# Mamba-2 and RWKV block on one core: every engine's order laid out as a cycle across block edges, token mixes from scaled copies, constants under two semaphores

## The chip, the cores and the metric

The kernel runs on one core of a Trainium2 chip. The metric is the device time of one execution in microseconds (us). TensorE (PE in the profile) multiplies matrices, VectorE (DVE), ScalarE (ACT) and GpSimd (POOL) compute elementwise, and SyncE (SP) issues the transfers. PEld is TensorE's weight load.

## The reference, cut to what matters

The input is 32 sequences of 256 tokens with 128 channels. After a layer norm there are two branches, and their product is added to the input:

```
xn = layernorm(x)
# branch 1: a state-space scan on layernorm(xn)
z, xs, B, C, dt = split(u @ W_in + b_in);  dt = softplus(dt + dt_bias)
h_t = exp(dt_t * A) * h_(t-1) + (dt_t * xs_t) B_t ;  y_t = h_t C_t + D_skip * xs_t
s = xn + (y * silu(z)) @ W_out + b_out
# branch 2: token mixes
x_prev = xn moved by one token
xr = mu_r * xn + (1 - mu_r) * x_prev ;  xk = mu_k * xn + (1 - mu_k) * x_prev
r = sigmoid(xr @ W_r.T) ;  k = relu(xk @ W_k.T)^2
g = silu(r * (k @ W_v.T))
out = x + s * g
```

## The kernel before

A block is 512 tokens (two sequences, four tiles of 128 tokens); there are 16 blocks. Each engine has its own program, written out by hand: the function `step(s)` holds what the engine does in stage s, and `steps` runs s = 0 to 17, the middle ones in a loop of two stages. Stage s handles three blocks at once: the projections, dt and the mixes of block s (flag `f`), the decay scans and masks of block s-1 (`b`), and the gate, output and residual of block s-2 (`o`); the norm of block s+1 runs ahead of them (`n`). Engines meet at semaphores alone: `wait_ge` holds the engine, and all that stands behind it in its order, until a counter has been reached.

What VectorE does for one block:

- `norm_stats` (L751), `norm_gaps`, `norm_mean`, `norm_deviations` (L770, q_all) and `norm_variances` (L776, L777): the norm. GpSimd then makes `xc` (L664) and, by a power, `rstd` (L670), and ScalarE the normalised `uh` (L512) and `xn` (L519).
- `log1p` (L799 for the first term, L802 for eight more), `dt_value` (L807), `dt_decay` (L813, dt_a), `dt_part` 0 to 3 (L822, L826, L828, L830): the step width dt and its split into bf16 parts.
- `mix` (L835): the two token mixes xk and xr, from `diff` (the difference of each token and the one before, which GpSimd makes at L676 in `difference`) and `xn_t`.
- `scan` (L781) and `mask_head` (L789), once for each of eight heads. TensorE spreads a head's decays over the partitions (`spread`, L258) into one of two PSUM buffers `bcast`; the scan runs there, and the mask is multiplied into `masks`. Every spread waits for the mask two heads earlier.
- `scale_off` (L866, y_off), `add_carry` (L842, y_sum), `gate_first` (L848, yz), `gate_output` (L854, gated_out), `add_residual` (L860) and `multiply_rkv` (L873).

TensorE applies the masks in two calls of `apply_masks` (L288), four heads each; y_sum waits for the second (`y_done`). The decays of the chunks take this path: dt parts, `sums` on TensorE (L371), an exponential on ScalarE (L625), the split on GpSimd (L719 to L725), `transpose_rows` on TensorE (L382), a copy to `decay_rows` on ScalarE (L642), and then the first spread of the block.

SyncE first issues x of block 0, then identity, cols, weights, rows, triangles and selectors (L216 to L222), then x of block 1. All six constants count on one semaphore, `consts_in`, and every engine that reads a constant waits for all six (96).

Of the kernel before, what the change touches and what calls it, by code (L numbers as in the profile page):

```python
# [7 lines left out]
P = 128  # L8
# [8 lines left out]
TILES = 4  # L17
# [31 lines left out]
def build(nc, x, weights, cols, rows, identity, bf16_consts, selectors, out):  # L49
# [4 lines left out]
    with ExitStack() as ctx:  # L54
# [42 lines left out]
        diff = sb("diff", [P, SEQS, SEQ])  # L97
# [44 lines left out]
        consts_in = sem("consts_in")  # L142
# [11 lines left out]
        diff_ready = sem("diff_ready")  # L154
# [82 lines left out]
        def _(pe):  # L237
# [3 lines left out]
            pe.wait_ge(consts_in, 96)  # L241
# [29 lines left out]
            def project_dt(p):  # L271
                mm(front[0][:, 32:64], share_b[:, :], row_parts[:, 0:HEADS].unsqueeze(1).to_broadcast([BIAS_ROWS, TILES, HEADS]),
                   start=True, stop=True, skip_group_check=True)
                for t in range(TILES):
                    last = mm(front[0][:, 32 + t * HEADS:32 + (t + 1) * HEADS], u_t[p][:, t * P:(t + 1) * P],  # L275
                              w_in[:, W_XD + INNER:W_XD + XD], start=False, stop=True, skip_group_check=True)
                last.then_inc(dt_ps, 1)

            def apply_masks(p, c):

                for q in range(SEQS):
                    for a, n in ((0, P), (1, C)):
                        at, to = q * SPAN + a * P, c * 2 * P + q * P + a * C
                        for h in range(4 * c, 4 * c + 4):
                            lane = 32 * (h % 4)
                            for r in range(2):
                                rows = slice(r * C, (r + 1) * C)
                                last = mm(y_ps[r][lane:lane + 32, to:to + n], dtx[p][rows, 2 * q + a, h * HEAD_DIM:(h + 1) * HEAD_DIM],  # L288
                                          masks[rows, h, at:at + n], start=False, stop=True, skip_group_check=True)
                last.then_inc(y_done, 1)  # L290
# [39 lines left out]
            def output(o, p):  # L330
                mm(misc[:, :], share_b[:, :], row_parts[:, HEADS:HEADS + D].unsqueeze(1).to_broadcast([BIAS_ROWS, TILES, D]),
                   start=True, stop=True, skip_group_check=True)
                for t in range(TILES):
# [4 lines left out]
                last.then_inc(out_ps, 1)  # L338
# [48 lines left out]
            def step(s, p, full=False):  # L387
# [9 lines left out]
                if b:  # L397
                    spread(gb, pb, 1)
# [644 lines left out]
```

## Time and profile before

| | us |
|---|---|
| median of 3 runs | 379.57 (378.89 to 380.4) |
| the profiled execution, whole | 378.4 |
| its span, first to last instruction | 376.5 |
| VectorE busy in it | 327.9 (87%) |
| TensorE busy | 319.4 (85%) |
| ScalarE busy | 283.4 (75%) |
| GpSimd busy | 226.2 (60%) |

The profiled execution took 1.9 us more than its span. Busy shares are means over a start, a long middle in which all blocks look alike, and an end, so the middle is read by itself. A row of a timeline gives start, duration, engine, line, operation, and in brackets how long the engine stood before it and what ended that.

### The profile page before, as it was taken

How to read it: one execution, taken by the hardware profiler on the slowest of the kernel's cores; microseconds unless marked ns; L12 is line 12 of the kernel's file. 1: busy time of each engine (PE TensorE's matmuls, PEld its weight loads, DVE VectorE, ACT ScalarE, POOL GpSimd, SP SyncE). 2: the span in 40 equal slices, each digit the busy share in tenths (PEclk: the TensorE clock that was granted, in tenths of full speed). 3: DMA queues.
4: the chain of work that ended last, by engine and by line, in shares of the span. 5: the costliest groups of instructions: out<-in, count | busy, mean ns of one | idle time of the engine just before them, and what ended most of it. 6: DMA issues, size and time to landing. Idle time of an engine off the chain costs nothing.

```text
span 376.5 us, 12510 instructions
## 1 busy us (share of the span) xinstructions
PE 319.4 (85%) x4356; PEld 234.2 (62%) x4356; DVE 327.9 (87%) x816; ACT 283.4 (75%) x657; POOL 226.2 (60%) x302
## 2 busy tenths in 40 slices
PE   0969698999898998899998989899998989898544
PEld 0746475757575766757685757667576757567343
DVE  2443989999999999999999999999999999897961
ACT  2566979888887979789788979798888889775400
POOL 4154765758586775757585866757575867644401
PEclk9987999999999999999999999999999999998965
DMA  7550000100000000000000000000000000001010
GB/s 218 168 173 25 0 4 2 30 1 27 7 2 28 0 28 0 28 2 28 0 0 28 0 28 0 28 0 28 0 28 0 0 28 0 28 1 31 2 30 28
DMA packets 17782, 9.95 MB, mean 26 GB/s; under 512 B 736, under 2 KB 17504, under 8 KB 17760
## 3 DMA queue, kind: packets, MB, share of 16 engines
q1 hardware_dynamic: 17760, 9.66, 8.6%
q8 instruction: 13, 0.21, 0.2%
q14 instruction: 9, 0.07, 0.1%
HBM read 5.46 MB, written 4.19 MB: 26 GB/s over the span
## 4 chain that ended last, share of the span: by engine, by line
PE 59%; issue 14%; ACT 11%; DVE 10%; POOL 3%; DMA 1%; SPq 1%; DVEq 1%; POOLq 0%; ACTq 0%
PE y_ps L288 8%; PE misc L336 8%; PE front L326 5%; PE bcast L258 5%; ACT L629 5%; DVE bcast L781 4%; PE front L436 4%; PE front L275 4%; PE front L344 4%; PE misc L315 3%; PE front L268 3%; PE front L428 3%; DVE masks L789 3%; PE front L303 2%; PE front L296 2%
## 5 line engine op out<-in xcount | busy, mean ns | idle before, releaser
L781 DVE TENSOR_TENSOR_SCAN bcast<-bcast,starts 128x384 f32<-128x384 f32 x128 | 118.9, 952 | 2.9 <-PE bcast L258 2.7
L789 DVE TENSOR_TENSOR masks<-bcast,g_all 128x384 f32<-128x384 f32 x128 | 67.1, 545 | 0.1
L664 POOL TENSOR_TENSOR xc<-x_all,mean 128x512 f32<-128x512 f32 x16 | 16.6, 1040 | 63.0 <-DVE q_all L770 63.0
L258 PE MATMUL bcast<-decay_rows,sel 128*128 128x384 bf16 x128 | 39.6, 330 | 11.3 <-DVE masks L789 8.9
L326 PE MATMUL front<-u_t,w_in 128*128 128x256 f32 x128 | 35.2, 402 | 12.2 <-ACT xn_t L529 12.2
L713 POOL TENSOR_TENSOR dtx<-xs,dt 128x256 f32<-128x256 f32 x64 | 37.4, 617 | 5.2 <-DVE dt L807 5.2
L288 PE MATMUL y_ps<-masks,dtx 64*32 64x128 f32 (+1 forms) x2048 | 34.7, 255 | 3.8 <-DVE masks L789 3.8
L670 POOL TENSOR_TENSOR rstd<-variances,minus_half 128x8 f32<-128x8 f32 x16 | 34.4, 2149 | 5.1 <-DVE variances L777 5.0
L258 PEld LDWEIGHTS bcast<-decay_rows,sel 128*128 128x128 bf16 x128 | 13.5, 106 | 38.4 <-DVE masks L789 23.8
L326 PEld LDWEIGHTS front<-u_t,w_in 128*128 128x128 f32 x128 | 22.9, 199 | 19.9 <-ACT xn_t L529 17.8
L261 PE MATMUL front<-u_t,w_in 128*128 128x512 f32 x64 | 34.6, 626 | 0.0
L288 PEld LDWEIGHTS y_ps<-masks,dtx 64*32 64x32 f32 x2048 | 29.4, 109 | 8.1 <-issue 7.5
L336 PEld LDWEIGHTS misc<-wraw,yz 128*128 128x128 f32 x256 | 32.7, 200 | 0.5
L336 PE MATMUL misc<-wraw,yz 128*128 128x128 f32 x256 | 32.8, 284 | 0.0
L802 DVE SCALAR_TENSOR_TENSOR poly<-poly,dt_exp 128x32 f32<-128x32 f32 x128 | 32.2, 251 | 0.2
L696 POOL TENSOR_TENSOR yz<-y_sum,z_silu 128x512 f32<-128x512 f32 x16 | 20.3, 1268 | 16.3 <-DVE y_sum L842 15.7
L533 ACT ACTIVATE y_ps<-xs_t,colc 128x256 f32<-128x256 f32 x64 | 26.6, 465 | 1.8 <-DVE yz L848 1.8
L676 POOL TENSOR_TENSOR diff<-xn_t 128x512 f32<-128x512 f32 x16 | 16.6, 1039 | 16.2 <-ACT xn_t L529 16.2
L842 DVE TENSOR_TENSOR y_sum<-y_ps,y_off 128x512 f32<-128x512 f32 x16 | 11.1, 691 | 14.5 <-PE y_ps L288 14.5
L645 ACT ACTIVATE dtx_r<-dtx_second 64x512 f32<-64x512 f32 x16 | 10.1, 628 | 17.3 <-POOL dtx_second L735 17.2
L719 POOL TENSOR_TENSOR decay_parts<-decays,zeros 128x80 bf16<-128x80 f32 x16 | 5.6, 353 | 27.5 <-ACT decays L625 27.5
L707 POOL TENSOR_TENSOR x_all<-gated_xn,x_all 128x512 f32 (+1 forms) x16 | 20.5, 1279 | 2.7 <-POOL gated_xn L704 2.4
(132 smaller groups left out, 872.1 us busy)
## 6 DMA issues: line engine op xcount, KB each, us to landing
x_all<-x SPq DMA_DIRECT2D x16, 256.0 KB, 2.7
out<-x_all SPq DMA_DIRECT2D x16, 256.0 KB, 2.2
wraw<-weights SPq DMA_DIRECT2D x1, 644.0 KB, 4.0
sel<-selectors SPq DMA_DIRECT2D x1, 320.0 KB, 4.8
triangles<-bf_consts SPq DMA_DIRECT2D x1, 128.0 KB, 4.1
rowc<-rows SPq DMA_DIRECT2D x1, 76.0 KB, 3.8
eye<-identity SPq DMA_DIRECT2D x1, 64.0 KB, 2.2
colc<-cols SPq DMA_DIRECT2D x1, 6.5 KB, 3.3
```

The source lines that it names most:

```text
L258: mm(bcast[h % 2][:, 0:WIDE], sel_head[:, h, :], decay_rows[p][:, :], start=True, stop=True).then_inc(bcast_ps, 1)
L261: mm(front[2 - c][:, :], w_in[:, W_XD + c * P:W_XD + (c + 1) * P], u_t[p][:, :], start=True, stop=True).then_inc(xst_ps, 1)
L288: last = mm(y_ps[r][lane:lane + 32, to:to + n], dtx[p][rows, 2 * q + a, h * HEAD_DIM:(h + 1) * HEAD_DIM], masks[rows, h, at:at + n], start ...
L326: last = mm(front[2 - c][:, q * SEQ:(q + 1) * SEQ], w_in[:, W_Z + c * P:W_Z + (c + 1) * P], u_t[p][:, q * SEQ:(q + 1) * SEQ].rearrange("p ...
L336: last = mm(misc[:, t * P:(t + 1) * P], yz[:, c, t * P:(t + 1) * P], wraw[:, at:at + D], start=False, stop=True, skip_group_check=True)
L533: last = fn(y_ps[r][:, c * 2 * P:(c + 1) * 2 * P].rearrange("p (q a j) -> p q a j", q=SEQS, a=2), xs_t[p][:, c, :].rearrange("p (q a r j) ...
L670: tt(rstd[:, :, :], variances[:, :, :], minus_half[:, :, :], ALU.pow).then_inc(rstd_ready, 1)
L707: tt(x_b, gated_xn[:, :, :], x_b, ALU.add).then_inc(residual_ready, 1)
L713: last = tt(dtx[p][:, t, :].rearrange("p (h e) -> p h e", h=HEADS), xs[:, t, :].rearrange("p (h e) -> p h e", h=HEADS), dt[:, t, :].unsque ...
L781: v.tensor_tensor_scan(bcast[h % 2][:, 0:WIDE], bcast[h % 2][:, 0:WIDE], starts[:, :, :].rearrange("p q i -> p (q i)"), 0.0, ALU.mult, ALU ...
L789: v.tensor_tensor(masks[:, h, :].rearrange("p (q i) -> p q i", q=SEQS), bcast[h % 2][:, 0:WIDE].rearrange("p (q i) -> p q i", q=SEQS), g_a ...
L802: v.scalar_tensor_tensor(out=q, in0=poly[:, (k + 1) % 2, :, :], scalar=coef[k], in1=e, op0=ALU.add, op1=ALU.mult).then_inc(dt_chain, 1)
```

## The change

The computation stays the same but for the form of the mixes. Four things change.

**Mixes.** GpSimd's difference is gone. ScalarE makes two scaled copies, `ak` = mu_k * xn and `ar` = mu_r * xn (`shares`), and VectorE adds (1 - mu) times the previous token. The factors `mu_rest` are made once at the start.

**Halves.** On TensorE apply_masks, carry, output, project_dt, the V product and the R product are each cut into two tasks, which other tasks may stand between. On ScalarE normalise_u and normalise_x, and on GpSimd dtx, are cut likewise.

**Orders.** The loop is gone. Each engine has a list of tasks for the stages up to 3, a list `step(s)` for s = 3 to 12, written out ten times, and a list for the rest. The list of a stage begins at another task than before, and late tasks of one block stand between early ones of the next. In a full stage VectorE now runs: scan 0; four log1p with the norm's gaps and mean; xk; xr; rkv; dt; y_sum and yz of the block before; dt_a; mask 0; scans 1 and 2; masks 1 and 2 with dt parts 0 and 1; residual; part 2; scan 3, mask 3; variances; part 3; scan 4; gated_out; masks 4 and 5 with scan 5 and the first log1p terms; bn_stats and scans 6 and 7; masks 6 and 7; y_off; and then scan 0 of the next block. New waits (`dtx_ready` before dt, `rstd_ready` before the variances, `final_ready` before gated_out, `skip_done` before xs_t) guard buffers.

**Constants.** The order of issue is cols, weights, identity, rows, triangles, selectors. The first four count on `consts_in` (64), the last two on `late_in`, for which only TensorE waits, ahead of the first product that reads them.

```diff
+        consts_in, late_in = sem("consts_in"), sem("late_in")
...
+            for s in range(3, 13):
                 body(s, s % 2)
-            with eng.Fori(1, (GROUPS - 2) // 2) as k:
-                body(k * 2 + 1, 1, True)
-                body(k * 2 + 2, 0, True)
-            for s in range(GROUPS - 1, GROUPS + 2):
-                body(s, s % 2)
+            after_loop()
 
...
             sp.dma_start(x_all[:, 0:TILES, :], x_tiles[:, 0:TILES, :]).then_inc(x_in[0], 16)
-            sp.dma_start(eye[:, :], identity).then_inc(consts_in, 16)
             sp.dma_start(colc[:, :], cols).then_inc(consts_in, 16)
             sp.dma_start(wraw[:, :], weights).then_inc(consts_in, 16)
+            sp.dma_start(eye[:, :], identity).then_inc(consts_in, 16)
             sp.dma_start(rowc[:, :], rows).then_inc(consts_in, 16)
-            sp.dma_start(triangles[:, :], bf16_consts).then_inc(consts_in, 16)
-            sp.dma_start(sel[:, :], selectors).then_inc(consts_in, 16)
+            sp.dma_start(triangles[:, :], bf16_consts).then_inc(late_in, 16)
+            sp.dma_start(sel[:, :], selectors).then_inc(late_in, 16)
...
@@ -527,6 +895,10 @@
                 after(act, xk_ready, g)
                 after(act, xr_ready, g)
                 fn(xn_t[:, :, 1:SEQ + 1], front[1][:, :].rearrange("p (q t) -> p q t", q=SEQS), ACT.Copy).then_inc(xnt_ready, 1)
+
+            def shares(g, dst, mu, ready, used):
+                after(act, used, g)
+                fn(dst[:, :, :], xn_t[:, :, 1:SEQ + 1], ACT.Copy, scale=colc[:, mu:mu + 1]).then_inc(ready, 1)
...
-            def mix(g, mu, dst, done, used):
-                dve.wait_ge(diff_ready, g + 1)
+            def mix(g, n, part, ready, dst, done, used):
+                dve.wait_ge(ready, g + 1)
                 after(dve, used, g)
-                v.scalar_tensor_tensor(out=dst[:, :, :], in0=diff[:, :, :], scalar=colc[:, mu:mu + 1], in1=xn_t[:, :, 0:SEQ],
+                v.scalar_tensor_tensor(out=dst[:, :, :], in0=xn_t[:, :, 0:SEQ], scalar=mu_rest[:, n:n + 1], in1=part[:, :, :],
                                        op0=ALU.mult, op1=ALU.add).then_inc(done, 1)
...
+            v.tensor_scalar(mu_rest[:, :], colc[:, C_MUR:C_MUR + 2], -1.0, 1.0, ALU.mult, ALU.add)
...
+            def step(s, p):
+                do_rows(s, p)
+                do_xs0(s + 1, 1 - p)
+                do_off1(s, p)
+                do_xs1(s + 1, 1 - p)
+                do_b0(s + 1, 1 - p)
+                do_mA0(s, p)
+                do_mA1(s, p)
+                do_v0(s, p)
+                do_xsT0(s + 1, 1 - p)
...
+            def step(s, p):
+                do_n0(s + 1, 1 - p)
+                do_gout(s - 1, 1 - p)
+                do_m4(s - 1, 1 - p)
+                do_L8(s, p)
...
+            def step(s, p):
+                do_xc(s + 1, 1 - p)
+                do_rstd(s + 1, 1 - p)
+                do_split(s, p)
+                do_resid(s, p)
+                do_dtx1(s, p)
+                do_dtxr(s, p)
+                do_dtx0(s + 1, 1 - p)
+                do_yz2(s + 1, 1 - p)
+                do_gxn(s + 1, 1 - p)
+
```

The order of VectorE about y_sum, in a full stage. Before, the last two masks of a block, its rkv, and the next block's first log1p and bn_stats stand ahead of y_sum:

```order
L789 TENSOR_TENSOR masks<-bcast,g_all 128x384 x2
L873 SCALAR_TENSOR_TENSOR rkv<-r_tanh,misc 128x512
L799 TENSOR_SCALAR poly<-dt_exp 128x32
L751 BN_STATS stats<-x_all 128x6 x4
L842 TENSOR_TENSOR y_sum<-y_ps,y_off 128x512
L781 SCALAR_TENSOR_TENSOR bcast<-bcast,starts 128x384
L802 SCALAR_TENSOR_TENSOR poly<-poly,dt_exp 128x32
L789 TENSOR_TENSOR masks<-bcast,g_all 128x384
L848 TENSOR_TENSOR yz<-y_ps,z_silu 128x4x128
```

After, ten or so instructions from both mixes to dt stand ahead of it:

```order
L1589 SCALAR_TENSOR_TENSOR xk_t<-xn_t,mu_rest,ak 128x512
L1555 SCALAR_TENSOR_TENSOR poly<-poly,dt_exp 128x32
L1589 SCALAR_TENSOR_TENSOR xr_t<-xn_t,mu_rest,ar 128x512
L1555 SCALAR_TENSOR_TENSOR poly<-poly,dt_exp 128x32
L1628 SCALAR_TENSOR_TENSOR rkv<-r_tanh,misc 128x512
L1555 SCALAR_TENSOR_TENSOR poly<-poly,dt_exp 128x32
L1522 SCALAR_TENSOR_TENSOR q_all<-m_gap,q_sum 128x4
L1561 SCALAR_TENSOR_TENSOR dt<-dt_raw,poly 128x32
L1596 TENSOR_TENSOR y_sum<-y_ps,y_off 128x512
L1602 TENSOR_TENSOR yz<-y_ps,z_silu 128x4x128
```

What moved: six instructions lay between the last mask and y_sum (L842, now L1596); now y_off, scan 0, both mixes, rkv and dt stand between them too.

TensorE from the V product to the first spreads of the next block, before:

```order
L476 MATMUL misc<-w_v,k_act 128x128 x4
L326 MATMUL front<-u_t,w_in 128x256 x4
L382 MATMUL front<-triangles,decay_parts 64x64 x12
L288 MATMUL y_ps<-masks,dtx 32x128 x8
L288 MATMUL y_ps<-masks,dtx 32x64 x8
L288 MATMUL y_ps<-masks,dtx 32x128 x8
L288 MATMUL y_ps<-masks,dtx 32x64 x8
```

The same work after, in which L261 is the spread, L264 project_xs, L295 apply_masks, L458 and L469 the V product, L271 the transposes of xs, and L357 project_bc:

```order
L264 MATMUL front<-u_t,w_in 128x512
L261 MATMUL bcast<-decay_rows,sel 128x384
L295 MATMUL y_ps<-masks,dtx 32x128 x8
L295 MATMUL y_ps<-masks,dtx 32x64 x8
L295 MATMUL y_ps<-masks,dtx 32x128 x8
L295 MATMUL y_ps<-masks,dtx 32x64 x8
L458 MATMUL misc<-w_v,k_act 128x128 x2
L271 MATMUL front<-eye,xs_t 128x128 x4
L469 MATMUL misc<-w_v,k_act 128x128 x2
L271 MATMUL front<-eye,xs_t 128x128 x4
L295 MATMUL y_ps<-masks,dtx 32x128 x8
L295 MATMUL y_ps<-masks,dtx 32x64 x8
```

What moved: the masks are applied behind the next block's first spread, the second four heads' behind the V product and the transposes of xs, with which its halves alternate.

VectorE at the start of the program, from its last setup instruction, before:

```order
L912 COPY bias_col<-bias_col 128x1
L799 TENSOR_SCALAR poly<-dt_exp 128x32
L751 BN_STATS stats<-x_all 128x6 x4
L802 SCALAR_TENSOR_TENSOR poly<-poly,dt_exp 128x32 x3
L835 SCALAR_TENSOR_TENSOR xk_t<-diff,colc,xn_t 128x512
L802 SCALAR_TENSOR_TENSOR poly<-poly,dt_exp 128x32
L758 TENSOR_TENSOR m_gap<-stats 128x4
```

After:

```order
L1668 COPY bias_col<-bias_col 128x1
L1503 BN_STATS stats<-x_all 128x6 x4
L1510 TENSOR_TENSOR m_gap<-stats 128x4
L1511 TENSOR_TENSOR q_sum<-stats 128x4
L1516 SCALAR_TENSOR_TENSOR mean<-m_gap,stats 128x4
L1518 TENSOR_TENSOR m_gap<-m_gap 128x4
L1522 SCALAR_TENSOR_TENSOR q_all<-m_gap,q_sum 128x4
L1529 TENSOR_SCALAR variances<-q_all 128x4
L1530 TENSOR_SCALAR variances<-q_all 128x4
L1503 BN_STATS stats<-x_all 128x6
L1552 TENSOR_SCALAR poly<-dt_exp 128x32
```

What moved: the norm of block 1 (L1503 to L1530) stood behind the first dt term of block 0 and among the others; now it stands whole ahead of them.

## Rows read from the trace of the kernel before

**Rows 1.** The page: busy us, share, instructions of each engine.

```profile
PE 319.4 (85%) x4356; PEld 234.2 (62%) x4356; DVE 327.9 (87%) x816; ACT 283.4 (75%) x657; POOL 226.2 (60%) x302
```

**Rows 2.** Windows: length, busy PE, PEld, DVE, ACT, POOL (instructions), clock, DMA, GB/s.

```profile
56.43:327.41 270.98, 247.45 (x3525) 180.85 (x3523) 261.36 (x648) 229.40 (x533) 182.19 (x235) 1.00 0.04 13
327.41:349.43 22.02, 19.15 (x255) 13.31 (x253) 19.43 (x40) 14.91 (x30) 10.04 (x16) 0.92 0.05 15
349.43:376.50 27.07, 13.12 (x178) 10.69 (x178) 16.16 (x25) 2.72 (x6) 5.03 (x4) 0.70 0.07 20
```

**Rows 3.** Groups by line on VectorE: busy, mean ns | idle before, releaser.

```profile
L802 DVE SCALAR_TENSOR_TENSOR poly<-poly,dt_exp 128x32 f32<-128x32 f32 x128 | 32.2, 251 | 0.2
...
L842 DVE TENSOR_TENSOR y_sum<-y_ps,y_off 128x512 f32<-128x512 f32 x16 | 11.1, 691 | 14.5 <-PE y_ps L288 14.5
...
L813 DVE TENSOR_TENSOR dt_a<-dt,neg_a 128x32 f32<-128x32 f32 x16 | 6.3, 396 | 0.0
L822 DVE CAST dt_a_parts<-dt_a 128x32 bf16<-128x32 f32 x16 | 6.3, 391 | 0.0
```

**Rows 4.** Instructions of tiles poly, dt_a: ns least/median/most, first and last start.

```profile
L802 DVE SCALAR_TENSOR_TENSOR poly<-poly,dt_exp x128: 166/178/1021, 18.6 to 335.0; 128x32 f32<-128x32 f32 x128
L799 DVE TENSOR_SCALAR poly<-dt_exp x16: 171/496/596, 17.8 to 324.9; 128x32 f32<-128x32 f32 x16
...
L813 DVE TENSOR_TENSOR dt_a<-dt,neg_a x16: 191/399/494, 22.7 to 338.3; 128x32 f32<-128x32 f32 x16
L822 DVE CAST dt_a_parts<-dt_a x16: 163/450/458, 22.9 to 340.8; 128x32 bf16<-128x32 f32 x16
```

**Rows 5.** Timeline of one full stage, VectorE and then GpSimd.

```profile
139.06 0.69 DVE L842 TENSOR_TENSOR y_sum<-y_ps,y_off 128x512 f32<-128x512 f32 x1 [0.60 <-PE y_ps L288]
...
140.53 0.76 DVE L802 SCALAR_TENSOR_TENSOR poly<-poly,dt_exp 128x32 f32<-128x32 f32 x1
...
139.97 1.27 POOL L696 TENSOR_TENSOR yz<-y_sum,z_silu 128x512 f32<-128x512 f32 x1
```

**Rows 6.** Timeline at 20.7 to 23 us, VectorE and then GpSimd.

```profile
20.77 1.02 DVE L777 TENSOR_SCALAR variances<-q_all 128x4 f32<-128x4 f32 x1
...
22.69 0.19 DVE L813 TENSOR_TENSOR dt_a<-dt,neg_a 128x32 f32<-128x32 f32 x1
...
20.73 1.04 POOL L664 TENSOR_TENSOR xc<-x_all,mean 128x512 f32<-128x512 f32 x1 [5.72 <-DVE q_all L770]
21.87 2.19 POOL L670 TENSOR_TENSOR rstd<-variances,minus_half 128x8 f32<-128x8 f32 x1
```

**Rows 7.** Groups by line on TensorE: masks applied, transposes of xs, V product.

```profile
L288 PE MATMUL y_ps<-masks,dtx 64*32 64x128 f32 (+1 forms) x2048 | 34.7, 255 | 3.8 <-DVE masks L789 3.8
...
L476 PE MATMUL misc<-w_v,k_act 128*128 128x128 f32 x128 | 19.9, 303 | 0.0
...
L268 PE MATMUL front<-eye,xs_t 128*128 128x128 f32 x128 | 16.7, 273 | 2.7 <-ACT xs_t L568 2.7
```

**Rows 8.** Groups by line: a copy of 512 columns on ScalarE.

```profile
L623 ACT ACTIVATE k_act<-k_relu 128x512 f32<-128x512 f32 x16 | 9.9, 618 | 0.0
```

**Rows 9.** DMA issues: count, KB, us to landing.

```profile
rowc<-rows SPq DMA_DIRECT2D x1, 76.0 KB, 3.8
```

**Rows 10.** Timeline of the start: SyncE's queue, VectorE, ScalarE.

```profile
2.74 0.43 SPq L220 DMA_DIRECT2D rowc<-rows  x1
...
8.52 0.31 DVE L885 COPY gated_xn<-colc 128x128 f32<-128x128 f32 x1 [3.30 <-DMA sel<-selectors]
...
35.67 0.96 DVE L781 TENSOR_TENSOR_SCAN bcast<-bcast,starts 128x384 f32<-128x384 f32 x1 [1.89 <-PE bcast L258]
...
24.14 1.28 ACT L512 ACTIVATE uh<-xc,rstd 128x128 f32<-128x128 f32 x4 [1.79 <-POOL rstd L670]
```

**Rows 11.** Timeline of the end, VectorE and then TensorE.

```profile
366.12 0.69 DVE L842 TENSOR_TENSOR y_sum<-y_ps,y_off 128x512 f32<-128x512 f32 x1 [1.78 <-PE y_ps L288]
...
368.68 3.62 PE L336 MATMUL misc<-wraw,yz 128*128 128x128 f32 x16
```

More of the change, by code:

```diff
@@ L238, in _ @@
             mm = nc.tensor.matmul
[L241 removed]
+            pe.wait_ge(consts_in, 64)
             beta = colc[:, C_BETA:C_BETA + 1]
@@ L272, in project_dt, with dt_bias @@
+            def dt_bias():
                 mm(front[0][:, 32:64], share_b[:, :], row_parts[:, 0:HEADS].unsqueeze(1).to_broadcast([BIAS_ROWS, TILES, HEADS]),
                    start=True, stop=True, skip_group_check=True)
[L274 to L290, printed above, removed]
+            def apply_masks(p, c, q):
+                for a, n in ((0, P), (1, C)):
+                    at, to = q * SPAN + a * P, c * 2 * P + q * P + a * C
+                    for h in range(4 * c, 4 * c + 4):
+                        lane = 32 * (h % 4)
+                        for r in range(2):
+                            rows = slice(r * C, (r + 1) * C)
+                            last = mm(y_ps[r][lane:lane + 32, to:to + n], dtx[p][rows, 2 * q + a, h * HEAD_DIM:(h + 1) * HEAD_DIM],
+                                      masks[rows, h, at:at + n], start=False, stop=True, skip_group_check=True)
+                if q == SEQS - 1:
+                    last.then_inc(y_done, 1)
@@ L328, in project_z, with output @@
                 last.then_inc(z_ps, 1)
[L330 to L333, printed above, removed]
+            def output(o, p, part):
+                if part == 0:
+                    output_bias()
+                for t in range(2 * part, 2 * part + 2):
                     for c in range(HALVES):
@@ new lines, in do_v1, with do_xsT1, do_mB0, do_mB1 @@
+            def do_v1(s, p):
+                for t in range(2, TILES):
+                    last = mm(misc[:, t * P:(t + 1) * P], k_act[:, t * P:(t + 1) * P], w_v[:, :], start=True, stop=True)
+                last.then_inc(v_ps, 1)
+            def do_xsT1(s, p):
+                transpose_xs(p, 1)
+            def do_mB0(s, p):
+                g, pb = s, 1 - p
+                pe.wait_ge(setup_dve, 2)
+                pe.wait_ge(masks_ready, g * 2)
+                apply_masks(pb, 1, 0)
+            def do_mB1(s, p):
+                pb = 1 - p
+                apply_masks(pb, 1, 1)
@@ new lines, in do_r1, with do_out1, do_dtn0 @@
+            def do_r1(s, p):
+                for t in range(2):
+                    last = mm(front[0][:, (t + 2) * P:(t + 3) * P], xr_t[:, 1, t * P:(t + 1) * P], wraw[:, W_R:W_R + P], start=True, stop=True)
+                last.then_inc(r_ps, 1)
+            def do_out1(s, p):
+                go = s - 2
+                output(go, p, 1)
+            def do_dtn0(s, p):
+                g = s
+                pe.wait_ge(r_tanh_ready, g + 1)
+                pe.wait_ge(ut_ready, g + 2)
+                project_dt(1 - p, 0)
@@ L501, in _ @@
+            steps(pe, before, step, after_loop)
         @block.scalar
@@ L649, in _ @@
+            steps(act, before, step, after_loop)
         @block.gpsimd
@@ L741, in _ @@
+            steps(pool, before, step, after_loop)
         @block.vector
@@ L999, in constants @@
+            steps(dve, before, step, after_loop)
 def constants():
```

1723 lines of the change are left out of this document (1361 added, 362 removed).

## Prediction

> **What bounds the kernel now.** I read the page's first part, then the windows of the like blocks, then VectorE's groups, then the two ends. Over the whole span VectorE is busy 87% and TensorE 85% [rows 1], which names no bound. The window from the first scan of block 1 (56.43) to that of block 14 (327.41) holds 13 stages in 270.98 us [rows 2]: 20.84 us each, with VectorE busy 261.36/13 = 20.10, TensorE 19.03, ScalarE 17.65 and GpSimd 14.01. In the middle VectorE is full but for 0.7 us a stage. Nearly all of that is one wait: y_sum stands 0.60 us for TensorE's masks in a full stage [rows 5], 14.5 us in 16 blocks with the longer ones at the ends [rows 3].
>
> Not all of VectorE's busy time is work. Its small instructions with SBUF operands are bimodal: an L802 takes 178 ns in the median, 251 in the mean and 1021 at most; L813 takes 191 at least and 396 in the mean, L822 163 and 391, L799 171 and, in the median, 496 [rows 3, 4]. The excess is 128 x 0.073 + 16 x (0.205 + 0.228 + 0.325) = 21.5 us, 1.3 a stage. Where it goes shows in rows 5: L802 begins at 140.53, GpSimd's yz ran from 139.97 to 141.24, and L802 ends at 141.29. At 20.77 an L777 takes 1.02 us and ends as xc ends [rows 6]. So a stage is 18.8 of work, 1.3 of being held by GpSimd, 0.7 of waits.
>
> The rule behind this is in the Trainium skill, SBUF — State Buffer, Who interferes with whom: a VectorE instruction that reads two SBUF operands and a GpSimd instruction that reads SBUF block each other for the whole instruction. The trace agrees for yz and xc and not for the power that makes rstd, during which (21.87 to 24.06) an L813 took 0.19 us [rows 6].
>
> The start and the end lie outside the like blocks. Block 0's first scan starts at 35.67 [rows 10], block 1's at 56.43, and from block 15's to the end there are 27.07 us [rows 2].
>
> **The middle.** Removed from VectorE's path: the wait at y_sum. From the last four masks on TensorE now needs the spread (0.2) and, interleaved, the masks in four halves (2 x 34.7/32 = 2.2), the V product (19.9/16 = 1.2) and the xs transposes (16.7/16 = 1.0) [rows 7]: 4.6 us from mask 6. VectorE has masks 7, y_off, scan 0, the mixes, rkv and some ten small instructions ahead of y_sum, about 5.0 us. Slack 0.4, so the wait goes: -0.6.
>
> Added: scan 3 is now followed by its own mask, a pipeline gap of about 0.1. The mixes keep their number, shape and two SBUF inputs: 0. ScalarE gains two copies of 512 columns like k_act's 0.618 [rows 8]: 17.65 + 1.2 = 18.9 a stage, still under VectorE, though it then has under 2 us of gaps where it had 3. GpSimd loses the difference, an operation of xc's shape, 1.04 [rows 6]. TensorE keeps its 19.0, with more switches between tasks. Hidden copies cost nothing as long as xst and the xs copies, which stand behind `ar`, come before TensorE's transposes; if not, 0.6 a stage lands on TensorE.
>
> Moved: the instructions that GpSimd can hold. Laid along the new order, GpSimd runs dtx and yz just when dt_a is issued (0.2 lost), xc when the variances are (0.5 to 1.0), the split and the second dtx when the first two log1p terms are (0.5), and the 64-row products when the third is (0.3). The other six log1p terms and both mixes fall in its idle time. That is 1.5 to 2.0 against 1.3: +0.2 to +0.7, bounded below by 1.3 less (no hold at all) and above by one whole 1.27 more. I take +0.3, since the difference's own 1.04 us on the port are gone.
>
> A stage is so 20.84 - 0.6 + 0.1 + 0.3 = 20.6, bounds 19.4 to 21.6. Of the 13 stages 11 are full: -0.24 x 11 = -2.6. In the last two VectorE has no norm to do; its instructions come to 0.7 less there (19.43 against 20.10 busy) [rows 2], so 20.1 and 19.6: -2.0. The next stage took 22.02, of which it worked 19.43, because y_sum waited long; nothing else holds it, so 19.4: -2.6.
>
> **The start.** `rowc`, issued at 2.74 and 3.8 in flight, is there by 6.6 [rows 9, 10], where all waited to 8.52 for the selectors: -1.9 for the chain up to the first dt. Then rstd of block 1 held ScalarE to 24.14 [rows 10]; its variances are now made before the first dt, at about 13, and rstd is ready when ScalarE comes. From there to the first scan ScalarE's order is the chain: uh, xn, tables, xn_t, silu, ak, k_act, silu, decay_rows. I lay it out with the same durations and come to 31, that is another -2.7. The stage from there to block 1's first scan had 20.76; it now leaves out y_sum, yz, gated_out and residual of older blocks (0.6 each, 2.4) and has no wait of note: 18.9. So 31.1 + 18.9 = 50.0 against 56.43: -6.4. Bounds: -1.9 alone, if ScalarE's new copies and TensorE's slow clock eat the rest, and -8.
>
> **The end.** rkv and y_sum of the blocks before, 0.6 each, now lie behind block 15's first scan: +1.2. rkv waits there for masks and V product on TensorE, up to 1.5 more. VectorE is idle for 10.9 of the 27.07 us anyway [rows 2], so most of this meets waits that are there: I take +1.5 in all. The last chain stays, y_sum at 366.12, the output product 3.62 us at the low clock, gate, residual, store [rows 11]. Bounds 0 and +3.
>
> **Sum**, against the profiled execution's 378.4 (376.5 of span and 1.9 around it, 1.2 under the median of the three runs): -6.4 - 2.6 - 2.0 - 2.6 + 1.5 = -12.1, 366.3. I say **366**.
>
> **The rivals.**
>
> 1. *No stage gets shorter* (0.18). The wait at y_sum goes, but TensorE (19.0 and more switches) and ScalarE (18.9) are so full that one of their waits takes its place, or GpSimd holds VectorE 0.6 more. For it: three engines above 90% of 20.6, a slack of 0.4. Then 366.3 + 2.6 + 0.5 x 2 + part of the start's gain, 370 to 376, say 372.
> 2. *GpSimd's holds nearly vanish* (0.07): 1.0 less a stage over 12 stages, 354. Against: split, dtx and yz still need 12 us of a stage, in which VectorE has small instructions.
> 3. *No change* (0.06): rival 1 with -1.9 at the start and +3 at the end: 378.
> 4. *Slower* (0.09): the loop from mask 6 over the spread, masks, V product and transposes to y_sum and back is the new bound. It decides from 5.0 us on; each 1 us beyond costs 13. At 6.4 (each of its eight switches and waits 0.2 longer than the rows) it is 366.3 + 1.4 x 13 = 384.
> 5. *GpSimd's power holds VectorE too* (0.02). It now runs as part 3 of dt is issued and would keep it for 2.1 us; the split, rows and first spread are behind that. Priced at 2.1 a stage, 366 + 27 = 393. The 0.19 in rows 6 speaks against it.
>
> Rival 5 is what the named section of the Trainium skill (SBUF — State Buffer, Who interferes with whom) gives if its rule holds for every GpSimd instruction that reads SBUF; by the trace it does not.
>
> **How the numbers follow.** The forecast has 0.58, its own range 360 to 371. The range 358 to 377 takes in rival 1 and leaves out 2 to 5 and the forecast's edges. What a measurement of this kernel can tell from no change is about 0.5%. Forecast, rival 1 and 2 are faster: 0.83; same 0.06; slower 0.11.
>
> **What the changed profile would show.** Block 0's first scan near 31 and block 1's near 50; if the first is above 33, the start's second step is wrong. Stages of 20.6 with y_sum not waiting; if y_sum or a scan waits more than 0.2 a stage, rival 1 or 4. Mean of L802's successor near 0.25 us; at 0.19, rival 2. ScalarE's two copies near 0.62 each. From the last block's first scan to the end 28.6. The prediction is wrong above all if a wait that the old order hid, at rows to spread or at xs to dtx, comes up in every stage.

## The result, and the profile after

The changed kernel takes 373.24 us in the median of four runs (372.18 to 374.65), the kernel before, measured beside it, 379.78. The ratio is 0.9841, with an interval of [0.9809, 0.9873]: 6.5 us faster, where 13.6 were forecast (366.0 against 379.57). The profiled execution is the longest of the four, 374.65 us with a span of 372.9, and so 3.75 us under the profiled one of before. The accounts by profile below therefore have to explain 3.75 us, and not 6.5. A second profile of the same kernel (experiment 3) is of an execution of 370.98 us; where the two differ, it is said.

The page of the changed kernel, busy us, shares and instructions:

```profile
PE 320.8 (86%) x4356; PEld 241.9 (65%) x4356; DVE 314.0 (84%) x817; ACT 301.6 (81%) x689; POOL 201.3 (54%) x286
```

Its windows, at the same landmarks as [rows 2] (first scans of blocks 1, 14 and 15, and the end; columns as there):

```profile
54.52:329.32 274.80, 249.62 (x3531) 190.26 (x3537) 245.92 (x634) 243.96 (x559) 158.69 (x219) 0.97 0.05 14
329.32:347.19 17.87, 15.84 (x293) 12.21 (x294) 17.32 (x37) 14.11 (x29) 9.07 (x14) 1.00 0.06 17
347.19:372.90 25.71, 14.25 (x283) 10.75 (x277) 18.77 (x28) 3.49 (x7) 5.74 (x6) 0.91 0.11 33
```

Against [rows 2], block 1's first scan comes 1.9 us earlier (54.52 for 56.43). The 13 stages behind it are 3.8 us **longer** (274.80 for 270.98, 21.14 each). The next stage is 4.15 shorter and the end 1.4. VectorE is busy 18.9 us of such a stage, where it had 20.1 of 20.84: it is no longer full. Its groups say why (busy us, mean ns | idle before, releaser):

```profile
L1534 DVE TENSOR_TENSOR_SCAN bcast<-bcast,starts 128x384 f32<-128x384 f32 x128 | 122.2, 957 | 23.4 <-PE bcast L261 23.3
...
L1555 DVE SCALAR_TENSOR_TENSOR poly<-poly,dt_exp 128x32 f32<-128x32 f32 x128 | 26.1, 204 | 0.3
...
L1596 DVE TENSOR_TENSOR y_sum<-y_ps,y_off 128x512 f32<-128x512 f32 x16 | 11.1, 691 | 1.6 <-PE y_ps L295 1.6
...
L1552 DVE TENSOR_SCALAR poly<-dt_exp 128x32 f32<-128x32 f32 x16 | 3.0, 188 | 19.5 <-ACT dt_exp L929 19.5
L1567 DVE TENSOR_TENSOR dt_a<-dt,neg_a 128x32 f32<-128x32 f32 x16 | 3.0, 187 | 0.1
```

The 14.5 us of y_sum's wait [rows 3] are gone, and so are most of GpSimd's holds: the log1p terms and dt_a come near their least times of [rows 4] (means of 204, 188 and 187 ns). But VectorE now stands 43 us for TensorE's spreads and ScalarE's dt_exp. Who is late there is told by TensorE's waits (us in total, times, longest):

```profile
PE front L284 <- ACT r_tanh L1029: 21.6, 15, 2.3
```

L284 is the first product of dt for the next block. In each stage TensorE stands 1.4 us before it, until ScalarE has made the tanh of the receptance. The chain that ended last, over that place of one stage (start, us, what; "issue" is time without a shown wait):

```profile
143.24 1.01 PE front L357 x8
144.26 0.27 PE bcast L261
144.53 0.87 PE front L498 x2
...
145.42 0.04 ACT k_relu L987
...
145.92 0.63 ACT gate L994
...
146.61 1.29 POOL gated_xn L1422
...
148.32 0.39 ACT xn L887
...
148.72 1.28 ACT L1015
...
150.42 0.39 ACT xn L887
150.80 0.48 ACT u_t L891
151.28 0.49 ACT r_tanh L1029
...
151.82 0.19 PE front L284
```

This is a ring. The k product (L498) lets ScalarE go on to gate; GpSimd's gated_xn waits for gate; ScalarE's scaling `normalise_x` (xn, L887) waits for gated_xn, since it writes the buffer that gated_xn two blocks back has read; the table load L1015, the other half of the scaling, u_t and the tanh stand behind it in ScalarE's order; TensorE's dt products, and then the masks, transposes and the next k product, stand behind the tanh. In the kernel before ScalarE had gate, table load and copies first, and the tanh ahead of the scaling.

After the wait TensorE's speed differs from stage to stage. TensorE's timeline in two stages of the changed kernel:

```profile
151.82 0.19 PE L284 MATMUL front<-row_parts,share_b 96*128 96x32 bf16 x1 [1.41 <-ACT r_tanh L1029]
...
153.25 1.06 PE L311 MATMUL front<-eye,xn 128*128 128x128 f32 x4
154.11 1.91 PE L334 MATMUL front<-u_t,w_in 128*128 128x256 f32 x4
...
173.46 0.19 PE L284 MATMUL front<-row_parts,share_b 96*128 96x32 bf16 x1 [1.41 <-ACT r_tanh L1029]
...
174.78 0.60 PE L311 MATMUL front<-eye,xn 128*128 128x128 f32 x4
175.21 1.03 PE L334 MATMUL front<-u_t,w_in 128*128 128x256 f32 x4
```

Windows over these products, with the granted clock third from the end:

```profile
153.25:156.02 2.77, 2.77 (x10) 2.14 (x9) 2.03 (x6) 2.17 (x6) 2.53 (x6) 0.50 0.04 9
...
174.78:177.30 2.52, 2.52 (x16) 2.03 (x14) 1.84 (x6) 2.45 (x6) 2.29 (x6) 1.00 0.00 0
```

In the first the granted clock is 0.50, the lower level of 1.2 GHz, and L311's four products take 1.06 us, L334's 1.91. A stage later, after the same wait of 1.41, it is 1.00 (2.4 GHz), and the same groups take 0.60 and 1.03. So there are two kinds of stage, here as windows from one y_off to the next:

```profile
95.98:116.78 20.80, 18.66 (x272) 14.18 (x271) 18.86 (x51) 18.75 (x44) 12.41 (x18) 1.00 0.05 15
...
138.68:160.31 21.63, 20.05 (x273) 15.39 (x271) 19.21 (x52) 18.31 (x43) 12.40 (x17) 0.92 0.05 15
```

Five of the 13 have a clock of 0.92 and 21.6 to 22.0 us. The other eight, at 1.00, have 20.42 to 21.34 and a mean of 20.76; the mean of the 13 is 21.16. The theory to be tested: the ring over the tanh sets the stage, 20.80 by itself, and the clock that falls in its wait adds the rest. The rival: the three engines are simply full.

### The profile page after: what moved, and what is told of

Its sections match the earlier page's. It is cut to its first block, busy times and chain, and to the rows that moved or that the text cites. A ratio compares the mean times of both kernels' runs of the same rounds, so it can differ in the third digit from the quotient of the medians.

```text
span 372.9 us, 11855 instructions
## 1 busy us (share of the span) xinstructions
PE 320.8 (86%) x4356; PEld 241.9 (65%) x4356; DVE 314.0 (84%) x817; ACT 301.6 (81%) x689; POOL 201.3 (54%) x286
## 4 chain that ended last, share of the span: by engine, by line
PE 58%; ACT 19%; issue 11%; POOL 5%; DVE 4%; DMA 1%; SPq 0%; ACTq 0%; POOLq 0%; DVEq 0%
PE front L264 9%; PE y_ps L295 8%; PE front L334 6%; ACT L1015 4%; POOL gated_xn L1422 4%; PE front L278 4%; ACT xn L887 4%; PE bcast L261 4%; PE misc L322 4%; PE front L357 4%; PE front L498 3%; PE front L271 3%; PE misc L458 3%; PE front L311 2%; ACT r_tanh L1029 2%
## 5 line engine op out<-in xcount | busy, mean ns | idle before, releaser
L1407 POOL TENSOR_TENSOR dtx<-xs,dt 128x256 f32<-128x256 f32 x32 | 19.1, 618 | 74.3 <-DVE dt L1561 69.9
L261 PE MATMUL bcast<-decay_rows,sel 128*128 128x384 bf16 x128 | 41.8, 343 | 4.4 <-DVE masks L1542 4.0
L334 PE MATMUL front<-u_t,w_in 128*128 128x256 f32 x128 | 41.0, 454 | 0.0
L295 PEld LDWEIGHTS y_ps<-masks,dtx 64*32 64x32 f32 x2048 | 28.5, 106 | 12.7 <-issue 12.3
L264 PE MATMUL front<-u_t,w_in 128*128 128x512 f32 x64 | 35.9, 650 | 0.0
L295 PE MATMUL y_ps<-masks,dtx 64*32 64x128 f32 (+1 forms) x2048 | 33.9, 248 | 1.3 <-DVE masks L1542 1.0
L344 PE MATMUL misc<-wraw,yz 128*128 128x128 f32 x256 | 34.5, 279 | 0.0
L344 PEld LDWEIGHTS misc<-wraw,yz 128*128 128x128 f32 x256 | 33.3, 196 | 0.6
L334 PEld LDWEIGHTS front<-u_t,w_in 128*128 128x128 f32 x128 | 27.9, 232 | 3.4
L322 PEld LDWEIGHTS misc<-g_all,dtx_r 128*128 128x128 f32 x128 | 19.0, 196 | 16.1 <-ACT p_bc L1067 8.7
L1415 POOL TENSOR_TENSOR yz<-y_sum,z_silu 128x512 f32<-128x512 f32 x16 | 20.4, 1275 | 13.3 <-DVE y_sum L1596 13.3
L1344 POOL TENSOR_TENSOR rstd<-variances,minus_half 128x8 f32<-128x8 f32 x16 | 26.4, 1649 | 0.1
L1555 DVE SCALAR_TENSOR_TENSOR poly<-poly,dt_exp 128x32 f32<-128x32 f32 x128 | 26.1, 204 | 0.3
L1422 POOL TENSOR_TENSOR gated_xn<-xn,gate 128x512 f32<-128x512 f32 x16 | 20.4, 1272 | 10.9 <-ACT gate L994 10.9
L887 ACT ACTIVATE xn<-xc,rstd 128x128 f32<-128x128 f32 x64 | 21.8, 390 | 5.2 <-POOL gated_xn L1422 5.2
L322 PE MATMUL misc<-g_all,dtx_r 128*128 128x128 f32 x128 | 20.9, 286 | 5.1 <-ACT p_bc L1067 5.1
L261 PEld LDWEIGHTS bcast<-decay_rows,sel 128*128 128x128 bf16 x128 | 12.8, 100 | 18.2 <-issue 9.1
L880 ACT ACTIVATE uh<-xc,rstd 128x128 f32<-128x128 f32 x64 | 21.8, 392 | 0.2 <-POOL rstd L1344 0.2
```

Source lines behind the costliest of these rows:

```text
L261: mm(bcast[h % 2][:, 0:WIDE], sel_head[:, h, :], decay_rows[p][:, :], start=True, stop=True).then_inc(bcast_ps, 1)
L264: mm(front[2 - c][:, :], w_in[:, W_XD + c * P:W_XD + (c + 1) * P], u_t[p][:, :], start=True, stop=True).then_inc(xst_ps, 1)
L334: last = mm(front[2 - c][:, q * SEQ:(q + 1) * SEQ], w_in[:, W_Z + c * P:W_Z + (c + 1) * P], u_t[p][:, q * SEQ:(q + 1) * SEQ].rearrange("p ...
L344: last = mm(misc[:, t * P:(t + 1) * P], yz[:, c, t * P:(t + 1) * P], wraw[:, at:at + D], start=False, stop=True, skip_group_check=True)
L887: fn(xn[p][:, t, :], xc[:, t, :], ACT.Copy, scale=rstd[:, 0, t:t + 1]).then_inc(xn_ready, 1)
L1344: tt(rstd[:, :, :], variances[:, :, :], minus_half[:, :, :], ALU.pow).then_inc(rstd_ready, 1)
```

## The experiments

"Stage" below is the mean of the 13 from the first y_off to the fourteenth, one profile each; the changed kernel has 21.16 (21.08 in its second profile) and the kernel before 20.85.

**1. The tanh first.** In every stage of ScalarE's order:

```diff
                 do_skip0(s + 1, 1 - p)
-                do_normx0(s + 1, 1 - p)
                 do_warmE(s + 1, 1 - p)
-                do_normx1(s + 1, 1 - p)
                 do_ut(s + 1, 1 - p)
                 do_tanh(s + 1, 1 - p)
+                do_normx0(s + 1, 1 - p)
+                do_normx1(s + 1, 1 - p)
```

> The changed kernel with ScalarE's order altered in one place of every stage: the table load, u_t and the tanh of the receptance stand ahead of the two parts of the next block's centred-input scaling, so that they no longer stand behind the wait for gated_xn. Theory T1 (what took back the gain in the middle stages is TensorE's 1.4 us wait for that tanh ahead of its dt products, and the lower granted clock that follows it in about half of the stages): the wait goes, the granted clock stays at 1.00, no stage of 21.6 to 22.0 us is left, and the stages come down from a mean of 21.1 to between 19.9 and 20.6 us, the whole to 360 to 367 us. Theory T2 (the stage is bound by what the engines have to do, and the wait is only where the slack shows): the same idle time shows at another wait, and the whole stays at 371 to 375 us. A third case: the next block's normalised input comes 1 to 2 us later, GpSimd and the transposes wait for it, and the time rises above 376 us.

Measured: 356.18 us, ratio 0.9418 [0.9395, 0.944], better than the 360 to 367 that were expected. The four parts of the span at the old landmarks (block 0's first scan at 31.92):

```profile
31.92:50.37 18.45, 15.18 (x134) 10.21 (x140) 16.84 (x46) 17.99 (x43) 10.48 (x16) 1.00 0.00 1
50.37:307.69 257.32, 242.98 (x3531) 184.41 (x3538) 249.09 (x635) 241.60 (x560) 160.18 (x222) 1.00 0.05 15
307.69:325.59 17.90, 15.86 (x293) 12.23 (x299) 17.35 (x37) 14.13 (x29) 9.09 (x14) 1.00 0.06 17
325.59:353.20 27.61, 17.05 (x283) 14.09 (x277) 18.79 (x28) 3.49 (x7) 5.75 (x6) 0.79 0.10 30
```

The wait at L284 falls from 21.6 us to 1.4, the clock is 1.00 through the middle, and a stage takes 19.79. The place of four instructions a stage on one engine is worth 4.2% by the two ratios, some 16 us; no engine has less to do. The rival of full engines is dead, and this version beats both kernels.

VectorE is now busy 19.2 of 19.79 us (249.09/13), with a little of GpSimd's holds back (L1555's mean 235 ns). Even so it is not what sets the stage. The chain that ended last runs over TensorE and ScalarE alone through the middle; here are its pieces between one k product and the next (start, us, what):

```profile
154.51 0.87 PE front L498 x2
...
157.68 1.24 issue
158.92 0.20 ACT table_warm L1015
...
160.03 1.26 ACT xn L887 x4
...
162.08 0.64 PE front L311 x4
...
164.76 0.59 ACT p_bc L1067
...
165.39 0.71 PE misc L322 x4
```

The "issue" of 1.24 is ScalarE's table load L1015. The four scalings are still in this chain, but now on the way to the transposes (L311), xn_t, a second table load, p_bc and the carry product (L322), and no longer ahead of the tanh. VectorE waits 0.45 us a stage in the mean, for a spread of TensorE:

```profile
166.30 0.97 DVE L1534 TENSOR_TENSOR_SCAN bcast<-bcast,starts 128x384 f32<-128x384 f32 x1 [0.35 <-PE bcast L261]
```

So with the ring over the tanh open, the next ring has 19.79 us.

**2. TensorE kept busy in the wait.** Five products of a zero block behind the output products:

```diff
                 if part == 1:
+                    for _ in range(5):
+                        last = mm(misc[:, :], nil[:, :], sel[:, 0:TOK], start=False, stop=True, skip_group_check=True)
                     last.then_inc(out_ps, 1)
```

> The changed kernel, with five matrix products of a zero block by the selectors (512 columns each) put on TensorE behind the output products, that is, ahead of its wait for the tanh of the receptance; they add zeros. It tests the clock's part of the loss alone: TensorE is busy through about 1.1 us of the 1.4 us in which it now waits, at nearly no delay to the products behind. If the lower granted clock (0.92 in the long stages) follows from that idle time, the clock stays at 1.00, the stages of 21.6 to 22.0 us come down to 20.4 to 20.9, and the whole to 366 to 370 us. If the clock has another cause, or TensorE is not what sets these stages, the mixture of long and short stages stays and the time is 373 to 378 us (the fillers' own 5 times some 0.2 us a stage at worst).

Measured: 372.65 us, 0.9841 [0.9818, 0.9865], no faster as a whole, where 366 to 370 were expected. But all 13 stages have a clock of 1.00, and ten of them 20.77 to 20.81 us:

```profile
135.65:156.45 20.80, 19.68 (x276) 14.59 (x276) 18.86 (x51) 18.75 (x44) 12.42 (x18) 1.00 0.05 15
```

Mean 20.84, so 0.32 less a stage, 4.2 us in all. Of these 3.2 were given back at the end: from the fifteenth y_off on it took 29.5 us against 26.3, with fillers that no tanh follows. That was tested:

**3. Without fillers at the end, beside the changed kernel.** `range(5)` becomes 0 for the last two blocks. The unaltered changed kernel ran beside it.

> The changed kernel with the five filling products as before, but not in the outputs of the last two blocks, where no tanh follows and the products only lengthen the way to the end (there the last stage and the end took 29.5 us against 26.3). If the clock's share of the loss is what the stages with fillers showed (13 stages 4 us shorter in all), this is 3 to 5 us faster than the changed kernel of the same call: 368 to 370.5 us. If the profile of the filled version was only a lucky execution, it is within 1.5 us of it.

> The changed kernel unaltered, as the partner in the same call for the two others: 372.5 to 374.5 us by its first measurement; its profile should again have a mixture of 20.4 to 20.8 us stages at a granted clock of 1.00 and of stages near 21.6 to 22.0 at 0.92.

Measured: 369.31 us, 0.9737 [0.9712, 0.9762], with a stage of 20.81 and no lower clock in the 13; the changed kernel again 373.08, 0.9837 [0.9802, 0.9871], with four stages of 21.4 to 21.9 at 0.92. The clock's part of the loss is 3.8 us by the two ratios, and work of 1.0 us a stage that is put into the wait costs nothing: the ring keeps its 20.80.

**4. Two doses of the ring.** The table load ahead of the scaling, which covers only the wait for gated_xn (0.38 us):

```diff
                 do_skip0(s + 1, 1 - p)
-                do_normx0(s + 1, 1 - p)
                 do_warmE(s + 1, 1 - p)
+                do_normx0(s + 1, 1 - p)
                 do_normx1(s + 1, 1 - p)
```

> A small dose of the last-but-three experiment: the changed kernel with one thing moved on ScalarE, the table load ahead of the first part of the centred-input scaling and not between its parts. The tanh stays behind the scaling; only ScalarE's 0.38 us wait for gated_xn gets covered by the 1.28 us load. If the stage is set by the ring from the k product over the gate, gated_xn, the scaling, the load and the tanh to the dt products (20.8 us long), it is 0.4 us shorter: even stages near 20.4, TensorE's wait for the tanh down from 1.4 to about 1.0, the whole 366 to 370 us. If the wait for gated_xn is itself all of the trouble (GpSimd as the cause), nearly the whole gain of the tanh-first order is there: 354 to 359 us. If the ring is not what binds: 372 to 375 us.

And in the order warmE, normx0, ut, tanh, normx1:

> A middle dose: on ScalarE the table load first, then the first half of the scaling (two instructions, 0.69 us), u_t and the tanh, then the second half. The tanh comes 0.4 + 0.65 = 1.05 us earlier than in the changed kernel. By the ring the stage is 20.8 - 1.05 = 19.75, so it meets the floor that the tanh-first order showed (19.79): 355 to 359 us, with TensorE waiting 0 to 0.3 us a stage for the tanh. If instead the length of the ring counts by a slower law (what is behind the tanh gets later by the same amount), about 361 us.

Measured for the first: 365.47 us, 0.9646 [0.9588, 0.9704], stage 20.47, with three in a row like this one

```profile
154.06:174.38 20.32, 18.66 (x273) 14.17 (x272) 19.85 (x52) 18.64 (x45) 12.47 (x18) 1.00 0.05 15
```

and two left at 0.92; TensorE waits 0.92 for the tanh. For the second: 355.26 us, 0.9368 [0.9308, 0.9427], stage 19.78. Most of its 13 stages have 19.75, and TensorE still waits 0.34 for the tanh in each. Put in order, ring by ring: 20.80, then 20.32 (expected 20.4), then 19.75 (expected 19.75), and 19.79 with nothing of the scaling ahead of the tanh. The time follows the length of the ring over the tanh until another ring of nearly the same length stands beside it (experiment 1), and the second dose is as good as taking all of the scaling out. In neither of the two fastest versions does the chain of a middle stage touch VectorE. GpSimd's wait is only one link of the ring.

**5. The constants alone, on the kernel before.**

```diff
-            sp.dma_start(triangles[:, :], bf16_consts).then_inc(consts_in, 16)
-            sp.dma_start(sel[:, :], selectors).then_inc(consts_in, 16)
+            sp.dma_start(triangles[:, :], bf16_consts).then_inc(late_in, 16)
+            sp.dma_start(sel[:, :], selectors).then_inc(late_in, 16)
```

with waits for 64 in place of 96, the identity issued behind the weights, and late_in waited for ahead of block 0's dt products.

> The kernel before with one part of the change: the constants under two semaphores, the two late ones waited for only ahead of the first dt products. Theory: the start's gain of the changed kernel (first scan at 32.8 instead of 35.7 us) is in part this; VectorE's first operation comes 0.8 us earlier and the time falls by 0.8 to 2 us. Rival: the first scan is held by work behind the transposes at a low clock, and nothing is left at the end: within 0.3 us of before.

Measured: 377.59 us, 0.9984 [0.9964, 1.0004], that is 0.6 us faster by the ratio, between the two expectations, with an interval that takes in no change. In its profile VectorE starts at 7.39 instead of 8.52, and block 0's first scan is not earlier (36.1 for 35.7). In these two profiles the 1.1 us are lost early. TensorE's timeline of the kernel before has, at the first input products of block 0:

```profile
13.18 3.07 PE L261 MATMUL front<-u_t,w_in 128*128 128x512 f32 x4
```

And that of the kernel with the constants alone:

```profile
12.04 3.75 PE L261 MATMUL front<-u_t,w_in 128*128 128x512 f32 x4
15.66 1.41 PE L275 MATMUL front<-w_in,u_t 128*128 128x8 f32 x8
```

The same four products start 1.14 earlier and take 0.68 longer, and the eight of dt behind them 1.41 for 1.04. That is not the doing of the edit: two profiles of the unaltered changed kernel start these products at 12.37 and 11.78 and take 3.75 and 2.48 us for them. A start read from one profile is therefore less certain than what was sought, and what the two semaphores are worth on this kernel is not resolved.

**6. The constants under one semaphore again, in the tanh-first version.** All six count on consts_in, and every engine waits for 96.

> The tanh-first version of the changed kernel with all six constants under one semaphore again. VectorE's and ScalarE's first work moves from 7.5 to about 8.5 us. If all of it comes through to the first scan the time is 1 us longer, 357 to 358 us. If the first four products of block 0 take it back, as in the kernel before with the constants alone (3.75 us for 3.07), the first scan stays at 31.9 and the time at 356 +- 0.5 us.

Measured: 357.69 us (356.24 to 359.77), 0.9428 [0.9382, 0.9473] against 0.9418 for experiment 1, measured at another time. The intervals overlap: what the two semaphores are worth is not resolved, here as on the kernel before. The profile, of the slowest of its six runs, starts VectorE at 9.23 for 7.50 and has block 0's first scan at 34.84 for 31.92; its stage is 19.78.

**7. The mixes alone, on the kernel before.** GpSimd's `difference` out; on ScalarE the first line behind the first z_silu, the second behind dtx_r:

```diff
+                    shares(g + 1, ak, C_MUK, ak_ready, xk_ready)
...
+                    shares(g + 1, ar, C_MUR, ar_ready, xr_ready)
```

> The kernel before with one part of the change: the token mixes made from two scaled copies on ScalarE, GpSimd's difference left out, the engine orders as before otherwise. If the near end of GpSimd's holds on VectorE (L1555 at 204 ns, 251 before) comes of having no such difference, it shows here, VectorE's busy time falls by 4 us or more, and the time by up to 4 us. If it comes of where the orders put GpSimd's work, VectorE's means stay within 5 percent of before. ScalarE gets 1.4 us more a stage; if ScalarE is near the bound of the stage in the old order the time rises, to 380 to 388 us.

Measured: 377.85 us, 0.9969 [0.9949, 0.9989], at most 0.5% faster. L808, its log1p term, has a mean of 248 ns (251 before), dt_a 399 (396); only the first term, L805, is held less (377 for 442). So the near end of the holds in the changed kernel comes not from leaving out the difference but from where the orders put the rest of GpSimd's work.

This run also shows what set the stage of the kernel before. A middle stage from y_off to y_off, before and here, and then y_sum in VectorE's timeline here, where the kernel before had a wait of 0.60 [rows 5]:

```profile
132.12:152.97 20.85, 18.97 (x274) 13.89 (x273) 20.17 (x51) 17.64 (x42) 14.02 (x19) 1.00 0.04 13
...
132.77:153.63 20.86, 19.00 (x274) 13.93 (x273) 20.04 (x52) 19.09 (x44) 13.00 (x18) 1.00 0.04 13
...
139.71 0.69 DVE L848 TENSOR_TENSOR y_sum<-y_ps,y_off 128x512 f32<-128x512 f32 x1 [0.74 <-PE y_ps L290]
```

VectorE has 0.13 us less to do, waits 0.14 longer for TensorE's masks, and the stage stays. The chain of such a stage of the kernel before lies to 72% on TensorE and to 8% on VectorE. Already there VectorE was nearly full and still not the bound.

**8. The mixes undone, with the ring open and with the ring in place.** `difference(s + 1)` back behind `do_dtx1` on GpSimd, `do_ak` and `do_ar` gone from ScalarE; once in the tanh-first version, once in the changed kernel.

> The tanh-first version of the changed kernel with the mixes' part of the change undone: the difference back on GpSimd (behind the first dtx of the block's second half), the two scaled copies gone from ScalarE. GpSimd gets 1.04 us a stage more (13.5 of 19.8), ScalarE 1.4 less. If the copies are worth nothing by themselves, as in the kernel before (ratio 0.997), it is 354 to 359 us and the mean of L1555 stays within 5 percent of 235 ns. If the difference holds VectorE with its memory traffic, VectorE, 98 percent busy now, gets up to 1.04 us a stage longer: 360 to 370 us. If it comes late for the mixes, VectorE waits for it: over 360 us with a wait shown there.

> The changed kernel (tanh behind the scaling, as it is) with the difference back on GpSimd and no scaled copies on ScalarE. With the tanh first, this edit lengthened the stage from 19.79 to 20.12 us, since VectorE was full there (held 0.6 us each at m_gap and q_sum). If the ring over the tanh sets the stage of the changed kernel, neither the copies nor the held VectorE lie on it: the even stages stay at 20.8 and the time at 372 to 375 us. If the copies on ScalarE delay the ring, it falls by up to 1.2 us a stage, to 358 to 366 us. If VectorE's holds count here too: 376 to 380 us.

Measured with the ring open: 360.07 us (357.4 to 361.85), 0.9516 [0.9456, 0.9575], stage 20.08 for 19.79. VectorE is busy 20.03 of 20.12 us. Its timeline and GpSimd's at one place:

```profile
131.81 0.62 DVE L1497 TENSOR_TENSOR m_gap<-stats 128x4 f32<-128x4 f32 x1
132.35 0.65 DVE L1498 TENSOR_TENSOR q_sum<-stats 128x4 f32<-128x4 f32 x1
...
131.80 1.18 POOL L1378 TENSOR_TENSOR dtx_second<-dtx,decays 64x256 f32<-64x256 f32 x2
```

Two operations of four elements, 0.15 each in the tanh-first version, are held for one dtx_second each, since the difference has pushed GpSimd's products 0.9 us back onto them (1.77 us behind y_off's start instead of 0.90). VectorE has no wait left in this stage, and the chain now runs over VectorE for 40% of it: here VectorE is the bound. Its 0.45 us of waiting in the tanh-first version takes up a part of the 0.97 of holds, and so the stage grows by 0.3 only. With the ring in place: 372.88 us, 0.9857 [0.9823, 0.9892], the same as the changed kernel, with six of the 13 stages at 20.80 and four at a clock of 0.92, though ScalarE has 1.1 us less to do. The same edit is worth 0.3 us a stage or nothing, by what bounds the stage.

## Why the prediction was wrong in size

The direction and the range held; the forecast gain was twice the measured one. Of the 13.6 us, 1.2 came from taking the sum of 12.1 off a profiled execution that was 1.2 under the median. Point by point, against the profiled spans:

- **"A stage is so 20.84 - 0.6 + 0.1 + 0.3 = 20.6": the step that failed.** It came out at 21.14, and the 13 stages gave +3.8 us where -4.6 were forecast, 8.4 of difference. The sum was made on VectorE alone. Of ScalarE it weighed only the load, "18.9 a stage, still under VectorE", and never what stands behind what in its new order: the tanh behind the scaling, the scaling behind gated_xn. A new wait was looked for at y_sum, rows and xs; it came at the tanh, where a ring of 20.80 us closes, and the clock that falls in its wait adds 0.3 a stage (experiments 2 and 3). That this place is the cause is shown by experiments 1 and 4. The premise under it, "in the middle VectorE is full but for 0.7 us a stage", took the fullest engine for the bound; by its chain and by experiment 7 a ring mostly over TensorE set the stage already. (The lower bound is also misadded: 20.84 - 0.6 + 0.1 - 1.3 is 19.0, not 19.4.)
- **Rival 1 was what came,** at 373.24 for its 372: "one of their waits takes its place". Its ground was not the one given. TensorE and ScalarE were not too full, as experiment 1 shows; ScalarE was late once a stage and idle elsewhere.
- **y_sum's wait goes: right,** 14.5 to 1.6 us.
- **GpSimd's holds, "+0.3": wrong in sign.** VectorE's busy time fell from 20.10 to 18.92 a stage; the mark for rival 2, L802's successor at 0.19, was nearly met at 0.204. With rival 2's mechanism and rival 1's both there, the first was hidden by the second. With the ring open the stage is 19.79, 1.05 less than before. As VectorE does not set that stage either, the 1.05 cannot be split into y_sum's wait and the holds; but with the difference back on GpSimd 0.3 of it is lost (experiment 8).
- **The copies cost nothing: right,** though they take 0.72 us each and not 0.62. With them gone and the ring in place nothing changed.
- **The start, -6.4: -1.9 came in this profile, and -5.0 in the second one of the same kernel.** The first scans of blocks 0 and 1 are at 32.78 and 54.52, and at 31.18 and 51.44, for a forecast of 31 and 50.0. How far the forecast failed here is therefore not settled. Of the stage between the two, forecast 18.9 (though 20.76 less 2.4 is 18.4), the profiles have 21.74 and 20.25, each with a wait of 2.3 for the tanh, the first with a clock of 0.84 in the window. With the tanh first it has 18.45, but 20.24 in experiment 6, so what the ring took here lies between nothing and 3.3. That the constants give 1.9 was wrong: VectorE started 0.8 and 1.4 earlier, for `rowc` took 4.9 and 4.4 us to land where [rows 9] have 3.8.
- **The next stage, 19.4: 17.87.** It has 37 instructions of VectorE for 40 [rows 2] and fewer holds. The forecast took its old busy time, 19.43, as fixed.
- **The end, +1.5: -1.4.** The output product of the last block, `366.69 1.95 PE L344` in TensorE's timeline, took 3.62 before [rows 11]; with the tanh first it took 3.39, and the end 27.61, for a forecast of 28.6. Two profiles with this product at nearly the same length so differ by 0.5 us of end, an estimate of what the move of rkv and y_sum cost; the -1.4 is the faster product (1.67) less 0.3. The second profile has 1.95 and an end of 25.9.
- **Rivals 3 to 5 did not come.** The loop from mask 6 to y_sum never bound. Rival 5 was not put to the test: in a middle stage GpSimd's power ran at 151.97, and part 3 of dt had been issued at 150.70.

## What to carry to other kernels

Where an order is rewritten, follow each instruction that another engine waits for back through everything ahead of it in its own queue, in time and around the stage's edge, until the ring closes; the longest ring, not the busiest engine, is the stage. An engine near 100% is no sign that it is the bound: VectorE at 97% still waited 0.45 us a stage for others, and moving four scalings behind one tanh was worth some 16 us with the same work. A gain on one engine (here fewer holds) can be present in full and not show until the ring over another is opened, so test an edit's worth in the version where its engine binds.

## What was unexpected of the hardware

- The granted clock fell in some stages and not in others after the same 1.41 us wait, and with five filling products in it, in none of 26 stages. What decides between two equal waits is open.
- At the start the first four input products took 3.75 us in the changed kernel, 3.07 in the one before, 2.88 in the tanh-first version and 2.48 in the second profile of the changed kernel. The windows over them print a granted clock of 1.00, but that is no reading: the clock entries of the traces begin only at 12.9 to 17.4 us, and a window without an entry prints 1.00. In all 13 traces those of the four products that end before the first entry took 1061 to 1194 ns, and those that start after it (six traces have some) 592 or 593. So the slow products end where the record begins, and that place differs by 3.6 us between the two profiles of the changed kernel.
- The power that makes rstd takes 1649 ns on GpSimd in the changed kernel and 2149 in the one before, on the same shapes; no run isolated why.
- The holds agree with the Trainium skill's page SBUF — State Buffer, section Who interferes with whom: "Issue order, not op shape, decides who blocks." In experiment 8 m_gap and q_sum stood behind dtx_second, and in the first dose of experiment 4 variances (L1529), 157 to 170 ns in the changed kernel, took 0.99 us while xc ran. It reads one tensor in SBUF, so the holds are not confined to instructions with two, as the prediction had it. VectorE's timeline of that kernel and then GpSimd's:

```profile
145.70 0.99 DVE L1529 TENSOR_SCALAR variances<-q_all 128x4 f32<-128x4 f32 x1
...
145.63 1.04 POOL L1338 TENSOR_TENSOR xc<-x_all,mean 128x512 f32<-128x512 f32 x1 [2.60 <-ACT xn L887]
```
